# The LSTM's input products of a recurrent stack: from fp32 matmuls in its own bank to split fp32r matmuls on pairs of steps

## The chip, the cores and the metric

The kernel runs on one core of one Trainium2 chip. The metric is the device time of one execution in microseconds (us). Unless said otherwise, every time below is of one profiled execution of the kernel before. Engines: TensorE (PE; PEld is its weight load), VectorE (DVE), ScalarE (ACT), GpSimd (POOL) and SyncE (SP, which issues the DMAs).

## The reference, cut to what matters

A batch of 64 sequences of 64 steps with 256 features passes four residual layers; cond is a condition of 64x256, and the initial hidden state of every recurrent layer.

```
x = x + rnn0(x, cond)        # h = tanh(x_t @ Wx + b + h @ Wh), step after step
x = x + attention(x, cond)   # 16 heads of 64: each step attends to itself, its two
                             # neighbours in time and a relay made of cond; then @ WO + b
x = x + lstm(x, cond):
    a = x_t @ Wx + b + h @ Wh                 # Wx, Wh: 256 x 1024
    i, f, o = sigmoid(three quarters of a);  g = tanh(the last quarter)
    c = f * c + i * g;  h = o * tanh(c)
x = x + rnn3(x, cond)        # as rnn0
```

All is float32.

## The kernel before, in words

**Layout.** x lies in SBUF transposed, features on the partitions (two tiles of 128), columns of 64 sequences for each step, in a ring `X` of 32 steps. States of the recurrent layers come out of TensorE with sequences on the partitions and are turned (transposed by a matmul with the identity) before the next step.

**Slots.** The four layers run as a pipeline over `SLOTS` = 80 slots. In slot s the first RNN does step s; keys are projected for u = s - `KEYS` (u is half of the heads of one pair of steps, so a step's worth of work), scores for s - `SCORES` (5), the mixing for s - `MIX` (7), the turn of the attention's result and its split at `TURN` (8), the relay's part is added at `FOLD` (8), the output projection of four steps runs in two slots of four from `OUT` (11) on, the LSTM's input products at `LSTM_X` (13), the LSTM's step at `LSTM` (14), the second RNN at `RNN3` (16). Each engine has its list of instructions written out by hand: in each slot the same functions in the same order, joined by semaphores. An engine works its list in order, so a wait holds up all that stands behind it.

**TensorE's order in a slot**: `rnn_step` (line 687, both RNNs), `lstm_step` (line 717), `turn_rnn` (699), `project_keys` to bank ps_k, `project_queries` to ps_q, `turn_att` (768), `lstm_inputs` (line 710), `turn_lstm` (line 724), `project_out` (ps_o, in two of four slots), and the inputs of the next RNN step (680). Keys, queries and the output projection use `exact` (lines 738 to 740): each operand is split into a high part in fp32r and the rest, also in fp32r, and three matmuls (high by high, high by low, low by high) stand for one. `lstm_inputs` and `lstm_step` use plain fp32 with 64 sequences as the stationary operand, once for each half of the gates; line 710 and line 717 leave eight records of 128x512 for a slot. Both add to bank ps_lstm, which `seed_gates` (line 355, ScalarE) fills with the bias ahead, once the gates of the step before are read.

**ScalarE's order**: tanh of the RNNs (332), seed of ps_rnn, `seed_queries` (347), every second slot the exponentials, `lstm_gates` (371), `seed_gates` (355), `keep_hidden` (363), `lstm_tanh_c` (375), `keep_keys` (390: ps_k to the ring `key`), in odd slots `split_xd` (400), `split_att` (407), `keep_h2` (380: the LSTM's turned state, for the next `lstm_step`), in odd slots `split_q`.

**VectorE's order**: the LSTM cell (514, 516, 520), `add_rnn0` (531), `lstm_hidden` (525), at the first half of a pair `normalise` (541 to 549), `weigh` (559), in odd slots `split_xd` (536), `products` (577), `sum_products` (584), at the second half `shift_scores` (589, 592), `split_att` (600), `add_lstm` (613), and every fourth slot `add_attention` (607). With MIX = 7 the first halves fall on odd slots.

**GpSimd's order**: in odd slots `less_condition` (266, x - cond, which waits for add_rnn0), `weigh_relay` (281), three additions of the mixed values (286, 288, 292), `fold_relay` (300), `add_rnn3` (306), in odd slots `split_q` (271).

**SyncE** moves half of each key tile to the other half of the partitions, twice (`move_keys`, lines 211 and 212), since the keys of a pair of steps come out one above the other; the scores of step u need the move of u + 2. It also stores every four finished steps and then loads four new ones into the ring. Weights are loaded at the start to regions that aren't in use yet (wq and wk in `key`, wv in `mix`, wo in `X`) and split in slots 0, 1 and 4.

## Time and profile before

| | us |
|---|---|
| median of three runs (lowest, highest) | 778.61 (778.04, 779.26) |
| the profiled execution's own time | 780.53 |
| its span, first to last instruction | 778.7 |
| TensorE busy | 743.4 (95%) |
| VectorE busy | 571.5 (73%) |
| GpSimd busy | 417.1 (54%) |
| ScalarE busy | 338.8 (44%) |
| mean granted clock of TensorE | 0.995 |

The profiled execution is 1.92 us longer than the median; 1.8 us of its time lie outside the span. A busy share is a mean over the start, the middle and the end of the pipeline, which have different limits.

### The profile page before, as it was taken

Reading aid. Unit: us, or ns where it says so; the run is one execution under the profiler, and the core shown is the slowest. Engines: PE = TensorE matmul, PEld = TensorE weight load, DVE = VectorE, ACT = ScalarE, POOL = GpSimd, SP = SyncE. Lnnn points to the kernel's source line nnn. Section 1 sums busy time; section 2 is a strip of 40 time slices with the busy share of each in tenths; the row PEclk is TensorE's granted clock in tenths of the full one; section 3 lists DMA queues with packets and bytes.
Section 4 is the critical chain, followed back from the end, with each engine's and each line's share of the span. In section 5 each row is a group of like instructions: output and inputs, shape, how many; then the busy total and the mean of one; then the engine's idle time right before and its main releaser. Section 6 shows DMA issues by size and latency. Waiting matters only on the chain.

```text
span 778.7 us, 12141 instructions
## 1 busy us (share of the span) xinstructions
PE 743.4 (95%) x4126; PEld 447.8 (58%) x4126; DVE 571.5 (73%) x923; ACT 338.8 (44%) x799; POOL 417.1 (54%) x452
## 2 busy tenths in 40 slices
PE   5799899999999999999999999999999999998886
PEld 2466665566565656656665656566566656563533
DVE  1358988896969878788969698787889696887111
ACT  2445344444535344444444353544444443534242
POOL 0106866574656656665746566566657465556001
PEclk9999999999999999999999999999999999999998
DMA  8713111111111111112111111110111111000000
GB/s 323 256 41 93 30 28 28 29 28 42 42 29 41 41 42 36 34 29 55 28 41 42 28 40 43 41 33 23 29 42 28 40 30 28 13 15 4 11 14 14
DMA packets 21037, 35.66 MB, mean 46 GB/s; under 512 B 3440, under 2 KB 10608, under 8 KB 20336
## 3 DMA queue, kind: packets, MB, share of 16 engines
q1 hardware_dynamic: 20976, 34.88, 16.3%
q8 instruction: 34, 0.56, 0.3%
q14 instruction: 27, 0.22, 0.1%
HBM read 13.89 MB, written 4.19 MB: 23 GB/s over the span
## 4 chain that ended last, share of the span: by engine, by line
PE 89%; DVE 5%; ACT 3%; issue 1%; POOL 1%; DMA 0%; SPq 0%; POOLq 0%; DVEq 0%; ACTq 0%
PE ps_lstm L710 15%; PE ps_lstm L717 14%; PE ps_rnn L680 9%; PE ps_rnn L687 7%; PE ps_o L738 4%; PE ps_o L739 4%; PE ps_o L740 4%; PE ps_k L740 4%; PE ps_k L739 4%; PE ps_k L738 4%; PE ps_q L739 3%; PE ps_q L738 3%; PE ps_q L740 3%; PE ps_att L768 3%; PE ps_hid L699 3%; PE ps_hid L724 2%
## 5 line engine op out<-in xcount | busy, mean ns | idle before, releaser
L286 POOL TENSOR_TENSOR mix<-mix 128x512 f32<-128x512 f32 x64 | 85.1, 1330 | 132.3 <-DVE mix L559 132.2
L717 PE MATMUL ps_lstm<-lstm_wh,h 128*64 128x512 f32 x512 | 133.5, 594 | 0.0
L710 PE MATMUL ps_lstm<-lstm_wx,X 128*64 128x512 f32 x512 | 124.0, 604 | 6.1 <-ACT ps_lstm L355 6.1
L332 ACT ACTIVATE rows<-ps_rnn 128x256 f32<-128x256 f32 (+1 forms) x80 | 30.5, 381 | 208.1 <-PE ps_rnn L687 208.1
L577 DVE TENSOR_TENSOR prod<-ps_q,key 128x1536 f32<-128x1536 f32 (+1 forms) x80 | 112.9, 1428 | 2.2 <-PE ps_q L740 2.1
L559 DVE TENSOR_TENSOR mix<-ps_w,key 128x1536 f32<-128x1536 f32 (+1 forms) x80 | 113.2, 1432 | 1.2
L584 DVE TENSOR_REDUCE score<-prod 128x24 f32<-128x1536 f32 x64 | 112.2, 1753 | 2.2
L514 DVE SCALAR_TENSOR_TENSOR gates<-gates,cell 128x128 f32<-128x128 f32 x64 | 26.9, 420 | 117.3 <-ACT gates L371 117.3
L266 POOL TENSOR_TENSOR xd<-X,cond 128x256 f32<-128x256 f32 x32 | 26.3, 822 | 136.6 <-DVE X L531 136.6
L680 PE MATMUL ps_rnn<-rnn_w,X 128*64 128x256 f32 x512 | 89.1, 397 | 0.5 <-ACT ps_rnn L340 0.5
L292 POOL TENSOR_TENSOR att<-mix 128x512 f32<-128x512 f32 x64 | 82.1, 1282 | 10.8 <-POOL mix L288 10.5
L687 PE MATMUL ps_rnn<-rnn_w,hid 128*64 128x256 f32 x512 | 84.1, 383 | 0.0
L288 POOL TENSOR_TENSOR mix<-mix 128x512 f32<-128x512 f32 x64 | 82.0, 1281 | 0.0
L281 POOL TENSOR_TENSOR mix<-relay_weight,relay_d 128x512 f32<-128x512 f32 x64 | 67.4, 1052 | 19.1 <-DVE relay_weight L547 18.6
L738 PE MATMUL ps_o<-att_hi,wo_hi 128*128 128x256 f32 x256 | 74.2, 290 | 0.0
L740 PE MATMUL ps_o<-att_hi,wo_lo 128*128 128x256 f32 x256 | 71.4, 279 | 0.0
L739 PE MATMUL ps_o<-att_lo,wo_hi 128*128 128x256 f32 x256 | 71.4, 279 | 0.0
L717 PEld LDWEIGHTS ps_lstm<-lstm_wh,h 128*64 128x64 f32 x512 | 42.3, 137 | 44.4 <-issue 35.8
L710 PEld LDWEIGHTS ps_lstm<-lstm_wx,X 128*64 128x64 f32 x512 | 31.6, 136 | 53.2 <-issue 53.2
L687 PEld LDWEIGHTS ps_rnn<-rnn_w,hid 128*64 128x64 f32 x512 | 46.0, 139 | 24.5 <-issue 2.2
L380 ACT ACTIVATE h<-ps_hid 128x128 f32<-128x128 f32 x64 | 17.8, 278 | 95.9 <-PE ps_hid L724 95.9
L306 POOL TENSOR_TENSOR X<-X,hid 128x128 f32<-128x128 f32 x64 | 30.9, 483 | 53.2 <-ACT hid L363 53.2
(95 smaller groups left out, 1422.0 us busy)
## 6 DMA issues: line engine op xcount, KB each, us to landing
key<-key SPq DMA_DIRECT2D x128, 128.0 KB, 2.3
out<-X SPq DMA_DIRECT2D x16, 256.0 KB, 2.5
X<-x_in SPq DMA_DIRECT2D x8, 256.0 KB, 3.2
rnn_w<-rnn_in SPq DMA_DIRECT2D x2, 512.0 KB, 8.8
...
```

What stands on the lines that cost most here:

```text
L286: nc.gpsimd.tensor_tensor(mix[:, 0], mix[:, 0], mix[:, 1], ALU.add).then_inc(mix_pair, 1)
L292: nc.gpsimd.tensor_tensor(att[:, u % 2], mix[:, 0], mix[:, 2], ALU.add).then_inc(att_done, 1)
L559: last = nc.vector.tensor_tensor(by_head(mix[:, j:j + n]), w.unsqueeze(2).broadcast_to([P, n * HH, HEAD_DIM]), by_head(key[:, h, a:a + n]) ...
L577: last = nc.vector.tensor_tensor(prod[:, j:j + n], ps_q[:].unsqueeze(1).broadcast_to([P, n, HALF]), key[:, h, a:a + n], ALU.mult)
L584: nc.vector.tensor_reduce(score[:, u % 2, 0:J].rearrange("p j h -> p (j h)"), by_head(prod[:]), AX.X, ALU.add).then_inc(summed, 1)
L680: nc.tensor.matmul(ps_rnn[layer * N:(layer + 1) * N, 0:D], X[:, k, columns(t)], rnn_w[layer][:, 0, k], start=False, stop=False, skip_group ...
L687: last = nc.tensor.matmul(ps_rnn[layer * N:(layer + 1) * N, 0:D], hid[:, (slot + 1) % 2, k, layer * N:(layer + 1) * N], rnn_w[layer][:, 1, ...
L710: nc.tensor.matmul(ps_lstm[half * N:(half + 1) * N], X[:, k, columns(t)], lstm_wx[:, k, half], start=False, stop=False, skip_group_check=True)
L717: last = nc.tensor.matmul(ps_lstm[half * N:(half + 1) * N], h2[:, k], lstm_wh[:, k, half], start=False, stop=(k == KT - 1), skip_group_che ...
L738: nc.tensor.matmul(dst, s_hi, m_hi, start=start, stop=False, skip_group_check=True)
L739: nc.tensor.matmul(dst, s_hi, m_lo, start=False, stop=False, skip_group_check=True)
L740: return nc.tensor.matmul(dst, s_lo, m_hi, start=False, stop=stop, skip_group_check=True)
```

## The change

- The LSTM's input products are made for a pair of steps (128 columns as the stationary operand), for half of the gates in each slot, by `exact` from a split x (`x2_hi`, `x2_lo`) and a split Wx (`wx_hi`, `wx_lo`): six matmuls of 128x512 a slot in `project_gates`, in place of `lstm_inputs`. They run at `GATE_X` = 12, in the bank ps_k, which they share with the keys.
- ScalarE seeds ps_k with the bias after it has copied the keys (`seed_gate_x`; in slots without keys at the end of the slot before), makes `x2_hi` in even slots (`split_x2`; VectorE makes `x2_lo`), copies the products to SBUF in two operations of 64 partitions (`keep_gate_x`), and seeds ps_lstm from there instead of from the bias (`seed_gates`, now after `keep_gate_x` and before `keep_h2`). `lstm_step` waits for that seed.
- Scores, mixing, turn, fold and output projection come one slot sooner. LSTM, RNN3 and SLOTS stay.
- To make room, the ring of keys has 6 places instead of 8, the ring of x 24 steps instead of 32, the split queries 2 buffers instead of 3; `mix` has three places, and the relay's part goes to `att`. The two moves of a key have semaphores of their own, and the second waits for a later mixing. Wx is loaded in slot 4, over wv, and doubled and split in slot 6; Wh and the second RNN's weights are loaded in slot 7.

The diff, cut to its core:

```diff
-RING = 8
+RING = 6
 PAIRS = T // 2
-XRING = 32
+XRING = 24
 KEYS = 2
-SCORES = 5
-MIX = 7
-TURN = 8
-FOLD = 8
-OUT = 11
-LSTM_X = 13
+SCORES = 4
+MIX = 6
+TURN = 7
+FOLD = 7
+OUT = 10
+GATE_X = 12
 LSTM = 14
 RNN3 = 16
 SLOTS = T + RNN3
...
-        lstm_wx = sb("lstm_wx", [KT, 2, G])
+        wx_hi, wx_lo = sb("wx_hi", [KT, 2, G], f32r), sb("wx_lo", [KT, 2, G], f32r)
         lstm_wh = sb("lstm_wh", [KT, 2, G])
...
-        gate_bias = sb("gate_bias", [G])
+        gate_bias = sb("gate_bias", [2, G])
...
-        prod = sb("prod", [J, HALF])
-        mix = sb("mix", [J + 1, HALF])
+        weighing = sb("weighing", [2 * J, HALF])
+        prod, mix = weighing[:, 0:J], weighing[:, J:2 * J]
...
-        q_hi, q_lo = sb("q_hi", [3, KT, P], f32r), sb("q_lo", [3, KT, P], f32r)
+        q_hi, q_lo = sb("q_hi", [2, KT, P], f32r), sb("q_lo", [2, KT, P], f32r)
...
+        x2_hi, x2_lo = sb("x2_hi", [KT, P], f32r), sb("x2_lo", [KT, P], f32r)
+        gate_x = sb("gate_x", [3, G])
...
-        stage_q = by_k(key_flat[:, 3 * E * KT:])
-        stage_v = by_k(mix[:].rearrange("p j c -> p (j c)"))
-        stage_o = X[:, :, XRING * N // 2:]
+        stage_k = by_k(key_flat[:, 2 * RING * HALF - KT * E:])
+        stage_q = by_k(weighing[:].rearrange("p j c -> p (j c)")[:, 0:KT * E])
+        stage_v = stage_x = lstm_wh[:].rearrange("p k h g -> p k (h g)")
+        stage_o = [gate_x[:].rearrange("p s c -> p (s c)")[:, 0:FC * D], rnn_w[1][:].rearrange("p a k c -> p (a k c)")]
...
-        X_LOADS = [(0, 2), (2, 8), (8, 16), (16, 32)] + [(a, a + CHUNK) for a in range(XRING, T, CHUNK)]
+        ld_wx = sem("ld_wx")
+        X_LOADS = [(0, 2), (2, 8), (8, 24)] + [(a, a + CHUNK) for a in range(XRING, T, CHUNK)]
...
-        def wait_moved(eng, u):
-            eng.wait_ge(key_moved[u % 4], 32 * (u // 4 + 1))
+        def wait_moved(eng, moved, u):
+            eng.wait_ge(moved[u % 4], 16 * (u // 4 + 1))
...
                 sp.wait_ge(keys_done, u + 1)
                 wait(sp, mix_done, u - 5)
-                sp.dma_start(key[N:2 * N, h, 2 * i % RING], src[0:N]).then_inc(done, 16)
-                sp.dma_start(key[0:N, h, (2 * i + 2) % RING], src[N:2 * N]).then_inc(done, 16)
+                sp.dma_start(key[N:2 * N, h, 2 * i % RING], src[0:N]).then_inc(moved_first[u % 4], 16)
+                wait(sp, mix_done, u - 3)
+                sp.dma_start(key[0:N, h, (2 * i + 2) % RING], src[N:2 * N]).then_inc(moved_second[u % 4], 16)
...
-            sp.dma_start(stage_o, wo_in.rearrange("p (k f) c -> p k (f c)", k=KT)).then_inc(ld_wo, 16)
+            load_x(2)
+            for k in range(KT):
+                sp.dma_start(stage_o[k], wo_in[:, k * FC:(k + 1) * FC].rearrange("p f c -> p (f c)")).then_inc(ld_wo, 16)
             sp.dma_start(out_bias[:], out_bias_in).then_inc(ld_ob, 16)
...
-            sp.dma_start(lstm_wx[:], lstm_x_in).then_inc(ld_lstm, 16)
-            sp.dma_start(lstm_wh[:], lstm_h_in).then_inc(ld_lstm, 16)
             sp.dma_start(hid[:, (RNN3 + 1) % 2, :, N:2 * N], cond_in).then_inc(ld_rnn3, 16)
-            sp.dma_start(rnn_w[1][:], rnn3_in).then_inc(ld_rnn3, 16)
...
+                if slot == 4:
+                    sp.wait_ge(av_mm, 2)
+                    sp.dma_start(stage_x, lstm_x_in.rearrange("p k h g -> p k (h g)")).then_inc(ld_wx, 16)
                 if slot == 7:
-                    sp.wait_ge(wo_lo_done, 1)
+                    sp.wait_ge(wx_lo_done, 1)
+                    sp.dma_start(lstm_wh[:], lstm_h_in).then_inc(ld_lstm, 16)
+                    sp.wait_ge(wo_lo_done, KT)
                     sp.wait_ge(relay_mm, 1)
-                    load_x(3)
+                    sp.dma_start(rnn_w[1][:], rnn3_in).then_inc(ld_rnn3, 16)
...
-                wait(pool, att_done, u)
+                wait(pool, att_turned, u - 1)
                 w = relay_weight[:, h].unsqueeze(2).broadcast_to([P, HH, HEAD_DIM])
-                nc.gpsimd.tensor_tensor(by_head(mix[:, J:J + 1]), w, by_head(relay_d[:, h:h + 1]),
+                nc.gpsimd.tensor_tensor(by_head(att[:, u % 2:u % 2 + 1]), w, by_head(relay_d[:, h:h + 1]),
...
-                nc.gpsimd.tensor_tensor(mix[:, 2], mix[:, 2], mix[:, 3], ALU.add).then_inc(mix_pair2, 1)
-                wait(pool, att_turned, u - 1)
+                nc.gpsimd.tensor_tensor(mix[:, 2], mix[:, 2], att[:, u % 2], ALU.add).then_inc(mix_pair2, 1)
...
             def seed_gates(t):
                 if t == 0:
                     act.wait_ge(primed, 3)
+                act.wait_ge(gate_x_kept, 2 * (t // 2) + 2)
+                wait(act, gates_done, t)
+                nc.scalar.activation(ps_lstm[:], gate_x[:, t % 3], ACT.Copy).then_inc(gate_seeded, 1)
+
+            def split_x2(i):
+                act.wait_ge(x2_done, i // 2 + 1)
+                wait(act, gate_x_mm, 2 * i)
+                nc.scalar.activation(x2_hi[:], X[:, :, pair_columns(i)], ACT.Copy).then_inc(x2_hi_done, 1)
+
+            def seed_gate_x(v):
+
+                if v == 0:
                     act.wait_ge(ld_gate_bias, 16)
                     act.wait_ge(gate_bias_doubled, 1)
-                wait(act, gates_done, t)
-                nc.scalar.activation(ps_lstm[:], gate_bias[:], ACT.Copy).then_inc(gate_seeded, 1)
+                wait(act, keys_done, min(v + GATE_X - KEYS + 1, T))
+                wait(act, gate_x_kept, v)
+                nc.scalar.activation(ps_k[:], gate_bias[:, v % 2], ACT.Copy).then_inc(gate_x_seeded, 1)
+
+            def keep_gate_x(v):
+                i, g = divmod(v, 2)
+                if v == 0:
+                    act.wait_ge(wo_lo_done, KT)
+                act.wait_ge(gate_x_mm, v + 1)
+                wait(act, gate_seeded, 2 * i - 1 + g)
+                for s in range(2):
+                    last = nc.scalar.activation(gate_x[g * N:(g + 1) * N, (2 * i + s) % 3], ps_k[s * N:(s + 1) * N],
+                                                ACT.Copy)
+                last.then_inc(gate_x_kept, 1)
...
-                wait(act, mix_done, u - 7)
+                wait(act, mix_done, u - 5)
                 nc.scalar.activation(key[:, h, (2 * i + 1) % RING], ps_k[:], ACT.Copy).then_inc(keys_done, 1)
...
-            def double_g():
-                act.wait_ge(ld_lstm, 48)
+            def double_wx():
+                act.wait_ge(ld_wx, 16)
+                w = stage_x.rearrange("p k (h g) -> p k h g", h=2)[:, :, :, 2 * P:3 * P]
+                for k in range(KT):
+                    nc.scalar.activation(w[:, k], w[:, k], ACT.Copy, scale=2.0).then_inc(wx_doubled, 1)
+                act.wait_ge(wx_doubled, KT)
+                nc.scalar.activation(wx_hi[:].rearrange("p k h g -> p k (h g)"), stage_x, ACT.Copy).then_inc(wx_hi_done, 1)
...
-                u = step_of(slot, LSTM_X)
-                if u is not None:
-                    seed_gates(u)
+                v = step_of(slot, GATE_X)
+                if v is not None and v % 2 == 0:
+                    split_x2(v // 2)
                 keep_hidden(slot)
                 if slot == 0:
                     split_w(wk_hi[:], stage_k, ld_wk, wk_hi_done)
@@ -462,14 +508,26 @@
                 u = step_of(slot, KEYS)
                 if u is not None:
                     keep_keys(u)
+                v = step_of(slot, GATE_X)
+                if v is not None and u is not None:
+                    seed_gate_x(v)
                 i = pair_ended(slot)
                 if i is not None:
                     split_xd(i)
                 u = step_of(slot, TURN)
                 if u is not None:
                     split_att(u)
+                if v is not None:
+                    keep_gate_x(v)
+                v = step_of(slot, LSTM - 1)
+                if v is not None:
+                    seed_gates(v)
                 if t is not None:
                     keep_h2(t)
+                v = step_of(slot + 1, GATE_X)
+                if v is not None and step_of(slot + 1, KEYS) is None:
+                    seed_gate_x(v)
+                i = pair_ended(slot)
                 if i is not None:
                     split_q(i)
...
+                    double_wx()
+                if slot == 10:
+                    double_wh()
+                    double_gate_bias()
...
+            def split_x2(i):
+                dve.wait_ge(x2_hi_done, i + 1)
+                wait(dve, gate_x_mm, 2 * i)
+                nc.vector.tensor_tensor(x2_lo[:], X[:, :, pair_columns(i)], x2_hi[:].bitcast(f32),
+                                        ALU.subtract).then_inc(x2_lo_done, 1)
...
-                    wait_moved(dve, u)
+                    wait_moved(dve, moved_first, u)
                 dve.wait_ge(keys_done, u + 1)
+                wait_moved(dve, moved_second, u)
                 if i < PAIRS - 1:
-                    wait_moved(dve, u + 2)
+                    wait_moved(dve, moved_first, u + 2)
                 else:
                     dve.wait_ge(padded, 2)
                 dve.wait_ge(q_mm, u + 1)
+                if u == 0:
+                    dve.wait_ge(wq_lo_done, 1)
...
+                v = step_of(slot, GATE_X)
+                if v is not None and v % 2 == 0:
+                    split_x2(v // 2)
...
+                if slot == 6:
+                    split_w(wx_lo[:].rearrange("p k h g -> p k (h g)"), stage_x,
+                            wx_hi[:].rearrange("p k h g -> p k (h g)"), wx_hi_done, wx_lo_done)
...
-            def lstm_inputs(t):
-                if t == 0:
-                    pe.wait_ge(doubled, 1)
-                pe.wait_ge(x2_done, t // CHUNK + 1)
-                pe.wait_ge(gate_seeded, t + 1)
-                for k in range(KT):
-                    for half in range(2):
-                        nc.tensor.matmul(ps_lstm[half * N:(half + 1) * N], X[:, k, columns(t)], lstm_wx[:, k, half],
-                                         start=False, stop=False, skip_group_check=True)
-
             def lstm_step(t):
                 wait(pe, h2_done, t)
+                if t == 0:
+                    pe.wait_ge(wh_doubled, 1)
+                pe.wait_ge(gate_seeded, t + 1)
                 for k in range(KT):
                     for half in range(2):
                         last = nc.tensor.matmul(ps_lstm[half * N:(half + 1) * N], h2[:, k], lstm_wh[:, k, half],
@@ -746,10 +818,22 @@
...
+                wait(pe, gate_x_kept, min(u + KEYS - GATE_X, T))
...
+            def project_gates(v):
+                i, g = divmod(v, 2)
+                if v == 0:
+                    pe.wait_ge(wx_lo_done, 1)
+                pe.wait_ge(x2_lo_done, i + 1)
+                pe.wait_ge(gate_x_seeded, v + 1)
+                for k in range(KT):
+                    last = exact(ps_k[:], (x2_hi[:, k], x2_lo[:, k]), (wx_hi[:, k, g], wx_lo[:, k, g]),
+                                 start=False, stop=(k == KT - 1))
+                last.then_inc(gate_x_mm, 1)
...
-                u = step_of(slot, LSTM_X)
-                if u is not None:
-                    lstm_inputs(u)
+                v = step_of(slot, GATE_X)
+                if v is not None:
+                    project_gates(v)
                 if t is not None:
                     turn_lstm(t)
```

## Rows read from the trace of the kernel before

**Rows 1.** Busy time by stretches: us, PE, PEld, DVE, ACT, POOL busy, PEclk, DMA, GB/s
```profile
58.00:112.00 54.00, 49.49 (x250) 34.47 (x251) 48.30 (x66) 24.08 (x62) 40.25 (x39) 1.00 0.22 54
112.00:640.00 528.00, 528.00 (x3089) 320.01 (x3085) 431.40 (x707) 242.31 (x570) 320.96 (x344) 1.00 0.14 35
640.00:779.00 139.00, 123.34 (x622) 67.73 (x620) 70.96 (x128) 50.80 (x125) 51.27 (x60) 0.98 0.06 16
```

**Rows 2.** The waits of TensorE over the whole run (us, times, longest)
```profile
PE ps_lstm L710 <- ACT ps_lstm L355: 6.1, 7, 1.0
```

**Rows 3.** The timeline of TensorE in slots 41 and 42 (start us, us)
```profile
404.16 0.48 PE L738 MATMUL ps_k<-wk_hi,xd_hi 128*128 128x512 f32 x1
...
405.64 0.40 PE L738 MATMUL ps_q<-wq_hi,q_hi 128*128 128x512 f32 x1
...
407.56 1.94 PE L710 MATMUL ps_lstm<-lstm_wx,X 128*64 128x512 f32 x8
...
409.43 0.33 PE L724 MATMUL ps_hid<-identity,gates 128*128 128x128 f32 x1
...
411.25 0.36 PEld L717 LDWEIGHTS ps_lstm<-lstm_wh,h 128*64 128x64 f32 x4
```

**Rows 4.** The timeline of ScalarE, slots 41 to 45
```profile
402.37 0.38 ACT L332 ACTIVATE rows<-ps_rnn 128x256 f32<-128x256 f32 x1 [4.42 <-PE ps_rnn L687]
...
404.71 0.60 ACT L355 ACTIVATE ps_lstm<-gate_bias 128x512 f32<-128x512 f32 x1
...
405.86 0.59 ACT L390 ACTIVATE key<-ps_k 128x512 f32<-128x512 f32 x1
...
409.80 0.28 ACT L380 ACTIVATE h<-ps_hid 128x128 f32<-128x128 f32 x1 [1.52 <-PE ps_hid L724]
...
411.68 0.39 ACT L332 ACTIVATE rows<-ps_rnn 128x256 f32<-128x256 f32 x1 [1.30 <-PE ps_rnn L687]
...
416.81 0.58 ACT L390 ACTIVATE key<-ps_k 128x512 f32<-128x512 f32 x1
...
417.29 0.59 ACT L407 ACTIVATE att_hi<-ps_att 128x512 fp32r<-128x512 f32 x1
...
445.23 0.38 ACT L332 ACTIVATE rows<-ps_rnn 128x256 f32<-128x256 f32 x1 [4.41 <-PE ps_rnn L687]
```

**Rows 5.** The timeline of VectorE and then of GpSimd, slots 41 and 42
```profile
406.19 0.27 DVE L541 TENSOR_REDUCE total<-weight 128x16 f32<-128x64 f32 x1
...
407.12 1.76 DVE L559 TENSOR_TENSOR mix<-ps_w,key 128x1536 f32<-128x1536 f32 x1
...
408.80 0.41 DVE L536 TENSOR_TENSOR xd_lo<-xd,xd_hi 128x256 fp32r<-128x256 f32 x1
...
413.18 0.41 DVE L613 TENSOR_TENSOR X<-X,h 128x128 f32<-128x128 f32 x1
...
414.68 1.13 DVE L516 SCALAR_TENSOR_TENSOR gates<-gates 128x128 f32<-128x128 f32 x1
...
422.38 0.27 DVE L589 TENSOR_REDUCE top<-score 128x16 f32<-128x64 f32 x1
...
413.40 0.51 POOL L306 TENSOR_TENSOR X<-X,hid 128x128 f32<-128x128 f32 x1
...
414.57 1.09 POOL L281 TENSOR_TENSOR mix<-relay_weight,relay_d 128x512 f32<-128x512 f32 x1
```

**Rows 6.** The instructions of line 211, the first of the two key moves
```profile
DMA to landing us min/median/max: 2.2/2.2/7.3
```

**Rows 7.** The timeline of VectorE and TensorE in the last slots
```profile
745.43 0.29 DVE L525 SCALAR_TENSOR_TENSOR gates<-gates 128x128 f32<-128x128 f32 x1 [0.37 <-ACT gates L375]
...
746.78 0.33 PE L724 MATMUL ps_hid<-identity,gates 128*128 128x128 f32 x1
...
767.85 1.97 PE L680 MATMUL ps_rnn<-rnn_w,X 128*64 128x256 f32 x4
```

**Rows 8.** The groups of instructions by line, each form: the split of wo
```profile
L496 DVE TENSOR_TENSOR wo_lo<-X,wo_hi 128x2048 fp32r<-128x2048 f32 x1 | 2.3, 2292 | 3.2 <-ACT wo_hi L411 3.2
```

65 lines of the change are left out of this document (35 added, 30 removed).

## The prediction

> **What bounds the kernel now.** I read the busy time by stretches first [rows 1]. From 112 to 640 us TensorE is busy for all of the 528.00 us, at a granted clock of 1.00; VectorE has 431.40, GpSimd 320.96, ScalarE 242.31. Before 112 us VectorE is nearly full (48.30 of the 54 us from 58 on), and after 640 TensorE has gaps (123.34 of 139). The waits of TensorE [rows 2] say the same: what it waits for the seeding of the LSTM's bank is 6.1 us, seven times and at most 1.0; the chain of waits inside the middle stretch names none. So in the middle a matmul saved is time saved, unless a wait takes its place; at the ends I have to look at the neighbours.
>
> The unit is the slot. One lasts 9.31 us without output projection, four in a row (two with it) last 42.86, so one with it lasts 12.12 line 332 in [rows 4]. 50 slots, 14 to 63, are of this kind, 12.5 groups of four. My clock inside a slot starts at 404.71, when the gates are ready line 355 in [rows 4].
>
> **The products themselves.** Before, line 710 has TensorE from 407.56 to 409.43, when the LSTM's turn (724) starts: 1.87 us [rows 3]. The new ones are six matmuls of 128x512 on split operands, which is what the keys are: 404.16 to 405.64, 1.48 us [rows 3]. That saves 0.39 a slot, 19.5 us over 50, if nothing waits.
>
> **ScalarE's chain behind them.** Three operations come between the last gate product and the hidden state: two copies to SBUF, the seed of the LSTM's bank and only then keep_h2. The keys show 1.70 us from the first product to the copy that follows the last (404.16 to 405.86) [rows 3, 4]; so the copies start at 407.56+1.70=409.26. One of 64x512 has no row; by columns it is line 390's 0.59, and since partitions can hardly make it slower, and half of them might make it faster, its bounds are 0.3 and 0.6. I take 0.59, with a pitch of 0.48 (416.81 to 417.29) [rows 4]: end at 410.33. The seed (line 355, 0.60 [rows 4]) ends at 410.95; in the slots in which it needs only copies of the slot before it starts without waiting for these to land, some 0.14 sooner. keep_h2 (0.28) ends at 411.2, where it ended at 410.08. TensorE wants to load h2 at 411.25 now, and 0.39 sooner, 410.86, after the change [rows 3]. With 0.1 for the signal it is 0.45 late in one kind of slot and 0.3 in the other. Only slots without output projection feel it: the others have 2.81 us of projection in between. Per group of four: 4x0.39 saved, less 0.45+0.3, is 0.81, and 12.5 groups give **10 us**. At the lower bound of the copy the wait is gone (19.5 us).
>
> **The seed ahead of them.** ps_k is shared now, so ScalarE must copy the keys out, then seed. Keys copied at 405.86+0.59=406.45, seed (0.60) done at 407.08; TensorE wants it at 407.56 [rows 3, 4]. Slack 0.4 after the signal: nothing, but thin. Behind that seed in ScalarE's queue stand split_xd and split_att, needed later than they come. split_x2 (256 columns every second slot, so between line 380's 0.28 and line 390's 0.59) stands ahead of keep_hidden where seed_gates (0.60) stood: nothing.
>
> **Scores a slot sooner.** The LSTM stays at 14 and the second RNN at 16, so there are 80 slots as before; it shortens nothing. It takes a slack away: the scores now multiply keys that were projected in the same slot and moved by a DMA. Keys kept at 406.45 and 2.2 us to landing [rows 6] is 408.7. In [rows 5] VectorE is there at 409.13 (weights normalised from 406.19 to 407.12, 0.93; mixing to 408.80, 1.68; split of xd 0.33). Even slots will have the normalising and the split of x2, so the same 409.1, no wait; odd ones the split of xd alone, so 408.2, and a wait of 0.5. From there to the end of add_lstm it needs 413.59-409.13=4.46, in odd slots also the shift of the scores, two small operations like line 589's 0.27: 413.6 in even, 413.7 in odd slots, against gates due at 413.93 (404.71+9.31-0.39+0.3). VectorE is just full in slots without output projection; those with it have 2.8 us to spare. Nothing on the path, with the cover gone.
>
> SyncE's second key move now waits for the mixing of its slot; behind it stand the next slot's first move, a store and a load, none needed within the slot. The count of moves is the same, X's reloads are 10 of four steps instead of 8, hidden by three slots. The ring of 6 splits the products and the mixing in every third pair instead of every fourth, two short operations for one long, hidden by VectorE's spare time in the slots with output projection.
>
> **The start.** Until slot 14 VectorE gets one more step of scores (at most the 4.46 above) and of mixing (1.68, with 0.93 for its weights) and the split of the input weights, which is as large as wo's 2.29 [rows 8]: 9.4 us. ScalarE has the high part of the same width, about 2 us, in slot 6, in front of the next tanh. TensorE's score products (1.48) come to slot 4. VectorE idles 5.7 us between 58 and 112 [rows 1]. Bounds 0 and 9.4; I take what exceeds the idle time, 3.7, as the nearest row: **4 us** lost.
>
> **The end.** One step of scores less among the last slots: 1.5 of TensorE's time. In the slots in which only the LSTM and the RNN are left, the seed in front of the products is gone: line 710 waited 1.0 there [rows 2], and the turn began at 746.78. Now the products run early and the turn waits for new_h, ready at 745.43+0.29; it starts at 745.85, 0.93 sooner [rows 7]. keep_h2 comes as before and is in time. Seven such slots: 6.5. Against it: the last step without products comes a slot earlier. In the last slots of that kind, after an idle time, four matmuls of line 680 alone took 1.97 us [rows 7], where in the middle sixteen of both layers passed between 409.43 and 411.25 [rows 3]; the granted clock of this stretch is 0.98 [rows 1]. The recurrent product of the last step falls into that now and takes about as long again (line 710, of the same size, 1.87): 2 lost. **6 us** gained.
>
> **Sum.** 10+6-4=12 us. The profiled execution took 780.53 us (span 778.7), so 768.5; it lies 1.9 above the median 778.61. Against the median: 778.6-12=**766.6**.
>
> **Rivals.**
> First, h2 is not late: the copies of 64 rows are short. Then 9 to 10 us more are saved, 757. Against it: lines 380 and 390 in [rows 4], 0.28 for 128 columns and 0.59 for 512, both on all partitions; nothing there speaks for a price by rows.
>
> Second, the slower one: **the seed of ps_k comes late**, in the slot behind one without output projection. In [rows 4] the keys of such a slot are copied at 416.81, where 405.86+9.31=415.17 was due: 1.64 late, since the LSTM cell on VectorE was. TensorE didn't care; now it would wait 1.64-0.4=1.2 us at project_gates. Once per group: 15 us, 781.6. In both such slots: 30 us, 797. It decides from a cell that is 0.4 late, and a mean stall of 0.5 in both slots (12/25) eats the whole gain. What made it late is seen in [rows 5]: line 516 took 1.13 us while GpSimd's line 281 ran from 414.57 to 415.66. The order changes here: the weights are normalised in even slots now, in odd ones less_condition goes first and waits for add_rnn0, so line 281 can't run over the start of the cell. GpSimd's last operation of a slot ends 5.03 after the mixing (408.88 to 413.91) [rows 5]; with 0.33 more that is 414.24, against a cell at 413.93. That is 0.3 late, inside the slack of 0.4, and little inside. The Trainium skill ("SBUF — State Buffer", Who interferes with whom) says that a VectorE instruction with two SBUF inputs and a GpSimd instruction that reads SBUF exclude each other, and the second to issue blocks until the first has finished. The trace agrees: line 516, with both inputs in SBUF, ended 0.15 after line 281. By that rule the cell behind an even slot would end 0.3 late and the forecast stands; any further delay of GpSimd would be paid in full.
>
> Third, nothing measurable: some of these waits, or a start 8 us longer. 774 to 780.
>
> **Chances.** Forecast (760 to 774) 0.53; h2 in time (about 757) 0.12; seeds late once or partly, or a longer start (774 to 782) 0.2; seeds late in both, or VectorE the bound (over 782) 0.15. 0.2% is 1.6 us, about what a measurement of this kernel can tell: faster than 777.0 0.72, within 0.08, slower 0.20. The range leaves out part of both ends: 756 to 784.
>
> **What would show it.** Right: slots of about 11.7 us with output projection, 9.2 to 9.3 without; six gate products in 1.48 us; line 717's first load waiting 0.3 to 0.45 for keep_h2 there; no wait at the gate products; end slots of 6.3 us. Wrong: a wait of TensorE for the seed of ps_k, or slots without projection over 9.4 us, or 8.9.

## The result, and the profile after

The kernel after took 773.63 us (median of eight runs, 771.84 to 775.93), the kernel before, beside it on the same chip, 778.72 (778.04 to 780.68). The ratio is 0.9931, with a 95% interval of 0.9918 to 0.9945: faster by 5.1 us, where 12 were forecast. The direction was right, the gain less than half.

The profiled executions are further apart: 780.53 (span 778.7) against 772.58 (span 770.8), 7.9 us. The first lies 1.8 above its median, the second 1.1 below. The table follows these two, so its differences are not those of the medians. A slot begins with the first matmul of `turn_rnn` (line 699 before, 778 after):

| part of the span | before | after | change | forecast |
|---|---|---|---|---|
| up to slot 14 | 113.22 | 120.39 | +7.17 | +4 |
| slots 14 to 63 | 535.82 | 522.17 | -13.65 | -10 |
| from slot 64 | 129.66 | 128.24 | -1.42 | -6 |
| span | 778.7 | 770.8 | -7.9 | -12 |

Two things have to be known to read this table. The output projection came a slot sooner, and its pairs of slots now fall on slots 14 and 15, 18 and 19 and so on up to 62 and 63; before, they were 15 and 16, 19 and 20, up to 63 and 64. So slots 14 to 63 hold 26 slots with projection, where they held 25, and one such slot (12.12-9.31=2.81 us longer than one without) has moved from the end to the middle. Like with like, the middle became 16.5 us shorter, and the end 1.4 longer. And the first slot began at 13.75 us after, at 13.38 before, so from slot 0 to slot 14 the change is 6.8.

In the middle a group of four slots now lasts 41.51 us (9.00, 9.25, 11.77, 11.49 from slot 44 on, starts 434.81, 443.81, 453.06, 464.83, 476.32), where it was 42.86. The stretches of the kernel after, next to [rows 1] (us, then PE, PEld, DVE, ACT and POOL busy, PEclk, DMA share, GB/s), with two short ones from the end:

```profile
58.00:120.00 62.00, 54.10 (x277) 37.99 (x275) 57.21 (x67) 31.42 (x72) 49.05 (x47) 1.00 0.22 59
120.00:642.00 522.00, 517.02 (x3060) 355.53 (x3058) 450.41 (x750) 334.55 (x751) 326.24 (x349) 1.00 0.15 37
642.00:771.00 129.00, 105.70 (x504) 64.22 (x502) 58.31 (x118) 68.19 (x159) 40.26 (x47) 0.97 0.05 15
700.00:710.00 10.00, 7.72 (x41) 6.34 (x43) 3.29 (x7) 3.39 (x8) 2.40 (x5) 0.83 0.01 3
740.00:750.00 10.00, 9.41 (x36) 5.30 (x35) 1.44 (x5) 6.04 (x13) 0.60 (x1) 0.83 0.09 28
```

TensorE now has gaps in the middle (517.02 of 522.00), and VectorE went from 431.40 of 528 to 450.41 of 522. What TensorE waits for, over the whole run, next to [rows 2]:

```profile
PE ps_k L810 <- DVE x_lo L604: 9.1, 5, 2.5
...
PE ps_hid L796 <- DVE gates L587: 5.7, 5, 2.0
PE ps_lstm L789 <- ACT h L416: 3.1, 13, 0.2
...
PE ps_k L810 <- ACT ps_k L380: 0.7, 2, 0.5
```

The wait of `lstm_inputs` for its seed is gone. In its place stand a wait for the low part of x2, five times and up to 2.5 us, all of them after slot 64, one for the LSTM's hidden product (line 587) in the last slots, in which the gate products run early, and the small late h2.

**TensorE in slot 44**, next to [rows 3]:

```profile
437.88 0.60 PE L852 MATMUL ps_att<-identity,att 128*128 128x128 f32 x4
438.23 0.48 PE L810 MATMUL ps_k<-wx_hi,x_hi 128*128 128x512 f32 x1
...
439.48 0.39 PE L812 MATMUL ps_k<-wx_hi,x_lo 128*128 128x512 f32 x1
439.71 0.27 PE L796 MATMUL ps_hid<-identity,gates 128*128 128x128 f32 x1
439.91 1.08 PE L759 MATMUL ps_rnn<-rnn_w,X 128*64 128x256 f32 x8
440.82 1.03 PE L766 MATMUL ps_rnn<-rnn_w,hid 128*64 128x256 f32 x8
441.94 1.94 PE L789 MATMUL ps_lstm<-lstm_wh,h 128*64 128x512 f32 x8
```

The six products take 438.23 to 439.71, 1.48 us, as forecast. Both sides of them are shorter too: from the turn of att to the first product 0.35, from the LSTM's turn to the RNN 0.20. The same places before, from its timeline of TensorE, had 0.53 and 0.26:

```profile
407.03 0.60 PE L768 MATMUL ps_att<-identity,att 128*128 128x128 f32 x4
...
409.69 1.08 PE L680 MATMUL ps_rnn<-rnn_w,X 128*64 128x256 f32 x8
```

So a slot without a new wait saves 0.63 (12.12 became 11.49), not 0.39. Then the late h2: between the first matmul of line 766 and that of 789 lie 441.94-440.82=1.12 us here, 451.19-449.92=1.27 in slot 45, and 0.86 before (410.60 to 411.46): late by 0.26 and 0.41, where 0.3 and 0.45 were forecast.

**ScalarE in slots 44 and 46**, next to [rows 4]:

```profile
438.51 0.60 ACT L443 ACTIVATE att_hi<-ps_att 128x512 fp32r<-128x512 f32 x1 [0.59 <-PE ps_att L852]
439.90 1.20 ACT L389 ACTIVATE gate_x<-ps_k 64x512 f32<-64x512 f32 x2 [0.79 <-PE ps_k L812]
441.01 0.58 ACT L366 ACTIVATE ps_lstm<-gate_x 128x512 f32<-128x512 f32 x1
441.61 0.28 ACT L416 ACTIVATE h<-ps_hid 128x128 f32<-128x128 f32 x1
...
455.20 0.31 ACT L411 ACTIVATE gates<-cell 128x128 f32<-128x128 f32 x1 [0.67 <-DVE cell L582]
455.42 0.58 ACT L426 ACTIVATE key<-ps_k 128x512 f32<-128x512 f32 x1
456.03 0.60 ACT L380 ACTIVATE ps_k<-gate_bias 128x512 f32<-128x512 f32 x1
```

The chain is the one that was worked out: two copies in 1.20 us, the seed, then h2. The last three lines are of slot 46, behind an odd slot: there the seed of ps_k ends at 456.63. TensorE in that slot:

```profile
456.12 0.60 PE L852 MATMUL ps_att<-identity,att 128*128 128x128 f32 x4
...
456.77 0.47 PE L810 MATMUL ps_k<-wx_hi,x_hi 128*128 128x512 f32 x1
```

The first gate product starts 0.65 after the turn of att instead of 0.35. It is 0.3 late, once per group: the size that the second rival gave the cell behind an even slot, and far from its 1.2.

**VectorE and GpSimd in slot 45**, next to [rows 5]:

```profile
445.43 0.29 DVE L582 SCALAR_TENSOR_TENSOR cell<-gates 128x128 f32<-128x128 f32 x1
445.64 0.28 DVE L593 TENSOR_TENSOR X<-X,hid 128x128 f32<-128x128 f32 x1
446.10 0.79 DVE L587 SCALAR_TENSOR_TENSOR gates<-gates 128x128 f32<-128x128 f32 x1 [0.17 <-ACT gates L411]
...
446.00 0.74 POOL L278 TENSOR_TENSOR xd<-X,cond 128x256 f32<-128x256 f32 x1 [1.03 <-DVE X L593]
```

The hidden product (587) takes 0.79 here and 0.29 in the even slots. The overlap with GpSimd that [rows 5] showed at line 516 is gone, and there is a new one.

### The profile page after: what moved, and what is told of

It reads as the page before. It is cut to its first block, busy times and chain, and to the rows that moved or that the text cites. A ratio compares the mean times of both kernels' runs of the same rounds, so it can differ in the third digit from the quotient of the medians.

```text
span 770.8 us, 12477 instructions
## 1 busy us (share of the span) xinstructions
PE 719.1 (93%) x3998; PEld 482.9 (63%) x3998; DVE 588.9 (76%) x965; ACT 456.4 (59%) x1025; POOL 420.1 (55%) x452
## 4 chain that ended last, share of the span: by engine, by line
PE 76%; ACT 9%; DVE 8%; issue 5%; DMA 2%; SPq 0%; POOL 0%; DVEq 0%; ACTq 0%; POOLq 0%
PE ps_lstm L789 15%; PE ps_k L810 8%; PE ps_k L812 7%; PE ps_k L811 7%; PE ps_rnn L759 6%; PE ps_rnn L766 5%; PE ps_o L810 4%; PE ps_o L811 4%; PE ps_o L812 4%; PE ps_q L811 3%; PE ps_q L810 3%; PE ps_q L812 3%; PE ps_att L852 3%; PE ps_hid L778 3%; ACT gate_x L389 2%
## 5 line engine op out<-in xcount | busy, mean ns | idle before, releaser
L294 POOL TENSOR_TENSOR att<-relay_weight,relay_d 128x512 f32<-128x512 f32 x64 | 68.2, 1066 | 120.7 <-DVE relay_weight L615 113.0
L648 DVE TENSOR_TENSOR weighing<-ps_q,key 128x1536 f32<-128x1536 f32 (+1 forms) x84 | 113.4, 1370 | 8.7 <-DMA key<-key 6.0
L299 POOL TENSOR_TENSOR weighing<-weighing 128x512 f32<-128x512 f32 x64 | 86.0, 1343 | 57.4 <-DVE weighing L627 57.4
L627 DVE TENSOR_TENSOR weighing<-ps_w,key 128x1536 f32<-128x1536 f32 (+1 forms) x84 | 113.4, 1369 | 1.1
L655 DVE TENSOR_REDUCE score<-weighing 128x24 f32<-128x1536 f32 x64 | 112.2, 1753 | 2.2
L389 ACT ACTIVATE gate_x<-ps_k 64x512 f32<-64x512 f32 x128 | 76.0, 593 | 63.2 <-PE ps_k L812 62.4
L304 POOL TENSOR_TENSOR att<-weighing 128x512 f32<-128x512 f32 x64 | 83.7, 1308 | 9.5 <-POOL weighing L301 0.4
L301 POOL TENSOR_TENSOR weighing<-weighing,att 128x512 f32<-128x512 f32 x64 | 82.3, 1286 | 0.0
L810 PE MATMUL ps_k<-wx_hi,x_hi 128*128 128x512 f32 x128 | 56.5, 442 | 10.7 <-DVE x_lo L604 9.1
L778 PEld LDWEIGHTS ps_hid<-identity,rows 128*128 128x128 f32 x160 | 16.1, 140 | 72.4 <-issue 52.5
```

What stands on the lines that cost most here:

```text
L299: nc.gpsimd.tensor_tensor(mix[:, 0], mix[:, 0], mix[:, 1], ALU.add).then_inc(mix_pair, 1)
L304: nc.gpsimd.tensor_tensor(att[:, u % 2], mix[:, 0], mix[:, 2], ALU.add).then_inc(att_done, 1)
L389: last = nc.scalar.activation(gate_x[g * N:(g + 1) * N, (2 * i + s) % 3], ps_k[s * N:(s + 1) * N], ACT.Copy)
L627: last = nc.vector.tensor_tensor(by_head(mix[:, j:j + n]), w.unsqueeze(2).broadcast_to([P, n * HH, HEAD_DIM]), by_head(key[:, h, a:a + n]) ...
L648: last = nc.vector.tensor_tensor(prod[:, j:j + n], ps_q[:].unsqueeze(1).broadcast_to([P, n, HALF]), key[:, h, a:a + n], ALU.mult)
L655: nc.vector.tensor_reduce(score[:, u % 2, 0:J].rearrange("p j h -> p (j h)"), by_head(prod[:]), AX.X, ALU.add).then_inc(summed, 1)
```

## The experiments

Each kernel was timed beside the kernel before, whose medians were 778.30 to 778.97. Line numbers in the profiles of edited kernels are shifted by a few.

| | edit | us | ratio, 95% | start | group | end |
|---|---|---|---|---|---|---|
| after | | 773.63 | 0.9918-0.9945 | 120.39 | 41.51 | 128.24 |
| e1 | before, scores sooner | 782.31 | 1.0036-1.0060 | 118.22 | 42.86 | 124.55 |
| e2 | split of x2 first at the end | 763.86 | 0.9796-0.9830 | 119.52 | 41.5 | 121.96 |
| e3 | h2 ahead of the second copy | 773.10 | 0.9923-0.9948 | 119.57 | 41.5 | 129.71 |
| e4 | exponentials later | 774.08 | 0.9928-0.9962 | 119.61 | 41.5 | 130.64 |
| e5 | hidden product first | 774.19 | 0.9925-0.9962 | 120.32 | 41.6 | 130.60 |
| e6 | loads later | 774.06 | 0.9917-0.9960 | 120.19 | 41.5 | 132.49 |
| e7 | e2, e3, e5 | 764.33 | 0.9798-0.9831 | 118.96 | 41.66 | 121.03 |
| e8 | e7, e6, wo's split first | 765.07 | 0.9788-0.9832 | 119.98 | 41.65 | 122.01 |
| e9 | keys before the tanh | 788.36 | 1.0103-1.0139 | 119.55 | 42.69 | 130.69 |
| e10 | e7 and e9 | 782.63 | 1.0021-1.0054 | 117.68 | 43.02 | 117.34 |
| e11 | e2 and e9 | 777.69 | 0.9955-0.9992 | 120.11 | 42.7 | 117.49 |
| e12 | e7, VectorE's wait filled | 760.87 | 0.9735-0.9782 | 118.64 | 41.28 | 121.83 |

(start: up to slot 14; group: four slots of the middle; end: from slot 64, in us of the profiled execution. Slot 0 began at 12.65 to 13.91 us in these executions, and a fall of TensorE's clock moves a start or an end by some 1.6 us, so smaller differences of these two columns say nothing.)

**e1: the sooner scores alone**, in the kernel before.

```diff
-SCORES = 5
-MIX = 7
-TURN = 8
-FOLD = 8
-OUT = 11
+SCORES = 4
+MIX = 6
+TURN = 7
+FOLD = 7
+OUT = 10
```

> The kernel before with only the offsets of scores, mixing, turn, fold and output projection one slot sooner; ring sizes, gate products and all else as before. Theory (the sooner scores themselves cost at the start: the move of the same slot's keys ends last there): slots 0 to 14 take 4 to 6 us longer than before, the middle group of four slots stays 42.86 us, the end is about 2 to 3 us shorter; 780 to 782 us in all. Rival (the start is longer because of the split of Wx, the sooner scores are free): start within 1.5 us of before, 776 to 778.5 us.

1.0048, slower. The groups stay at 42.86 us and the start grows by 5.0 (4.5 from slot 0 on). The middle is 2.8 longer (538.63), by the moved projection slot alone, and the end 5.1 shorter, 2.8 of it by the same slot. VectorE's waits ahead of its products up to 118 us, in e1 ("issue" is a wait for nothing that the profile shows):

```profile
DVE prod L577 <- DMA key<-key: 7.8, 5, 4.1
DVE prod L577 <- issue: 2.3, 3, 1.7
```

The kernel before has no wait for a key move there. So the sooner scores are 5.0 of the 7.2 us by which the start grew (4.5 of 6.8 from slot 0 on); slot 6, in which Wx is doubled and split, has 1.1 of the rest (10.18 us, 9.09 before).

**e2: at the end, x2 split ahead of the gates and the cell**, on ScalarE and on VectorE, from slot 66.

```diff
+                v = step_of(slot, GATE_X)
+                if v is not None and v % 2 == 0 and (slot >= T + KEYS):
+                    split_x2(v // 2)
                 t = step_of(slot, LSTM)
                 if t is not None:
                     lstm_cell(t)
```

> The changed kernel, with the split of x for the gate products ahead of the LSTM's gates (ScalarE) and cell (VectorE) from slot 66 on, and nowhere else. Theory (in the slots without keys TensorE reaches the gate products before the split, which stands behind the cell): the five waits for x_lo, 9.1 us in the changed kernel, fall under 1 us, the granted clock of the last stretch rises to nearly 1, and 7 to 10 us are saved: 764 to 767 us. Rival (the late part is the seed of ps_k or the LSTM chain behind it, the split only the last of several): the waits move to the seed or to new_h, under 3 us saved, over 770.

763.86: 9.8 us below the kernel after by the medians, 7.1 by the spans. The wait and the time went as in the theory, the granted clock did not: its mean is 0.990 in the profiled execution (0.993 in that of the kernel after). The wait for x_lo is gone; slots 68, 70, 72 and 74 fall from 8.30, 13.51, 8.51 and 9.81 us to 6.58, 9.09, 6.27 and 6.27, while slot 69 grows from 7.15 to 10.44, since a wait of 2.35 us for att and a fall of the clock lie in it now. What e2 took away, in the kernel after (slot 70):

```profile
698.96 0.44 PE L778 MATMUL ps_hid<-identity,rows 128*128 128x128 f32 x2
700.65 0.66 PE L852 MATMUL ps_att<-identity,att 128*128 128x128 f32 x4 [1.25 <-POOL att L304]
702.93 0.79 PE L810 MATMUL ps_k<-wx_hi,x_hi 128*128 128x512 f32 x1 [1.63 <-DVE x_lo L604]
703.53 0.63 PE L811 MATMUL ps_k<-wx_lo,x_hi 128*128 128x512 f32 x1
703.95 0.63 PE L812 MATMUL ps_k<-wx_hi,x_lo 128*128 128x512 f32 x1
...
706.21 0.28 PE L812 MATMUL ps_o<-att_hi,wo_lo 128*128 128x256 f32 x1
```

Without keys and scores TensorE comes to the gate products 1.6 us before VectorE, which does the whole cell first, has made the low part; behind that wait the products stand 0.43 apart instead of 0.23, until 706. That is the 0.83 of the granted clock in the stretch 700 to 710: the lower of the two levels, 1.2 GHz, for a third of it.

**e3: h2 ahead of the second copy**, so that it is in time.

```diff
-                if v is not None:
-                    keep_gate_x(v)
-                v = step_of(slot, LSTM - 1)
-                if v is not None:
-                    seed_gates(v)
+                if v is not None and v % 2 == 1:
+                    keep_gate_x(v, (0,))
+                w = step_of(slot, LSTM - 1)
+                if w is not None:
+                    seed_gates(w)
                 if t is not None:
                     keep_h2(t)
+                if v is not None:
+                    keep_gate_x(v, (1,) if v % 2 == 1 else (0, 1))
```

> The changed kernel with another order on ScalarE: in even slots seed of the LSTM's bank and keep_h2 before the two copies of the gate products, in odd slots only the copy that the seed needs before seed and keep_h2. Theory (keep_h2 and the seed are late for the next recurrent product, 0.26 and 0.41 us in two of four slots): these gaps go, the group of four falls from 41.5 to 40.9 us or a little less if the seed of ps_k holds; 8 us saved over 12.5 groups, 765 to 767 us. Rival (VectorE bounds these slots, so the wait comes back at the seed of ps_k): under 3 us saved, over 770.

No gain: 773.10. The waits for h2 are gone (slots 44 and 45 last 8.69 and 9.08), and this one of TensorE has come:

```profile
PE ps_k L811 <- ACT ps_k L380: 8.3, 17, 0.8
```

The group is 41.5 as before: what slots 44 and 45 gain, slot 46 gives back (12.25 instead of 11.77).

**e4: the exponentials behind the copy of the keys**, before slot 14, so that the keys move sooner at the start.

```diff
-                if u is not None and u % 2 == 0:
+                if u is not None and u % 2 == 0 and not (slot < LSTM):
                     exponentials(u // 2)
...
+                w = step_of(slot, MIX)
+                if w is not None and w % 2 == 0 and slot < LSTM:
+                    exponentials(w // 2)
```

> The changed kernel with the exponentials behind keep_keys on ScalarE in the slots before 14. Theory (in the start, where VectorE is the bound, the exponentials wait for the scores' shift, the keys behind them are late, and the products wait for the move: two waits of 1.1 and 1.3 us): these waits go and 2 to 2.5 us are saved, 770.5 to 771.5 us. Rival (VectorE's work alone bounds the start): nothing saved, 773 to 774.

Nothing: 774.08, and VectorE's waits for a key move are 6.6 us (6.0 in the kernel after). One of them can be followed: SyncE issues this key move behind the two large loads of slot 7,

```profile
67.91 0.58 SPq L257 DMA_DIRECT2D lstm_wh<-lstm_h_in  x1
68.61 0.55 SPq L260 DMA_DIRECT2D rnn_w<-rnn_in  x1
71.36 0.47 SPq L219 DMA_DIRECT2D key<-key  x1
```

and it lands 5.5 us after its issue, where the median of these moves is 2.2. VectorE, which waits for it, goes on at 77.00:

```profile
77.00 1.82 DVE L651 TENSOR_TENSOR weighing<-ps_q,key 128x1024 f32<-128x1024 f32 x2 [1.53 <-DMA key<-key]
```

In the kernel after the same move was issued 2.9 us later (74.27), landed after 3.4, and VectorE went on at 77.80. From slot 0 on that is 64.05 us, and 64.35 in e4: the move was issued sooner, as the edit meant, and landed no sooner.

**e5: the hidden product ahead of the RNN's addition**, to take it out of GpSimd's way.

```diff
+                if t is not None:
+                    lstm_hidden(t)
                 u = step_of(slot, 0)
                 if u is not None:
                     add_rnn0(u)
                 if slot == 0:
                     split_w(wk_lo[:], stage_k, wk_hi[:], wk_hi_done, wk_lo_done)
-                if t is not None:
-                    lstm_hidden(t)
```

> The kernel after, with the hidden product (lstm_hidden) ahead of the RNN's second addition (add_rnn0) on VectorE; no work is left out. Theory: in the slots behind a projection GpSimd's xd now starts just before the hidden product and makes it 0.78 us long where it was 0.29, and the wait of the gate products for the seed of ps_k (0.29 us, once per group of four) comes from this; ahead of the addition it takes about 0.3 us again, it ends 0.4 to 0.5 us sooner in the odd slots, the group of four slots falls from 41.52 us to 41.0 to 41.3 and the time by 3 to 6 us (768 to 771). Rival: the addition that now stands behind it takes the longer time instead and its turn (the RNN's) comes late by as much, or VectorE's total sets the group: 41.4 to 41.6, time unchanged within 1 us.

The rival was right: 774.19, group 41.6. Line 587 takes 0.29 in the odd slots again, but it waits longer for the tanh of the cell, since the addition no longer fills that time. The line of that wait in the kernel after, then in e5:

```profile
DVE gates L587 <- ACT gates L411: 14.0, 64, 0.4
```

```profile
DVE gates L587 <- ACT gates L411: 24.1, 64, 0.4
```

Of what was won from GpSimd (0.5 once in two slots) most went into this wait (0.16 in each).

**e6: the loads later**, with the edit of e4.

```diff
-                if slot == 7:
+                if slot == 10:
                     sp.wait_ge(wx_lo_done, 1)
                     sp.dma_start(lstm_wh[:], lstm_h_in).then_inc(ld_lstm, 16)
...
                 if slot == 10:
-                    double_wh()
                     double_gate_bias()
+                if slot == 12:
+                    double_wh()
```

> The kernel after, with the exponentials behind the keeping of the keys before slot 14, the loads of the LSTM's recurrent weights and the RNN's second weights in slot 10 instead of slot 7, and the doubling of the recurrent weights in slot 12 instead of 10; no work is left out. Theory: of the 7.2 us that the start became longer, some are waits of VectorE for a key move that stands in the DMA engines behind 1.5 MB of loads (it landed 5.6 us after its issue); with the loads later the waits in slots 8 and 9 (1.1 to 1.5 us each) go, the start falls by 1.5 to 2.5 us. The wait in slot 4 (3.6 us) stays, since nothing there changes. Rival: the key moves of slots 8 and 9 are late from their own issue, not from the loads: the start stays at 119.6 to 120.4 us; or the loads now meet a key move of slot 11 instead and the wait moves there.

774.06, start 120.19. Of the three waits for a key move two are left, with the same 6.0 us in sum and the same longest, 3.6: the rest is one of 2.4 in place of two that were shorter.

**e7: the orders of e2, e3 and e5 together.**

> The kernel after, with three edits together: split_x2 ahead of the gates and the cell from slot 66, the second half of keep_gate_x behind keep_h2, and the hidden product ahead of the addition on VectorE; no work is left out. Theory: the end is worth 9.8 us, as it was alone, and the order of the copies, worth nothing alone since the wait came back at the seed of ps_k, is worth something once VectorE gets 0.5 us of the odd slots back: group of four at 40.7 to 41.1 us, 7 to 10 us over the middle, time 754 to 758. Rival: the end alone counts, and the group stays above 41.3 us: 762 to 764.

The rival: 764.33, no better than e2 alone. The group is 41.66, with the wait for the seed of ps_k 26 times, 10.3 us.

**e8: e7, the later loads, and wo's split ahead of the products in slot 4.**

```diff
+                if slot == 4:
+                    dve.wait_ge(wo_hi_done, KT)
+                    for k in range(KT):
+                        split_w(wo_by_k(wo_lo)[:, k], stage_o[k], wo_by_k(wo_hi)[:, k], wo_hi_done, wo_lo_done)
                 u = step_of(slot, SCORES)
                 if u is not None:
                     products(u)
```

> The three edits of e7 and the later loads of e6, and in slot 4 the split of the output projection's low parts ahead of the products instead of behind them on VectorE, so that it fills VectorE's wait for the key move there; no work is left out. Theory: the waits for key moves at the start that cost about 5 us go down to 1 to 2 us: start 115.5 to 117.5 us instead of 119.5, time 3 to 4 us below that of e7. Rival: the key move of slot 4 is not what sets the start (the weights' splits and doublings on VectorE and ScalarE are): start 118.5 to 120 us, time within 1 us of e7 less what e6 gained.

The rival again: 765.07. VectorE waits 2.8 us for key moves at the start instead of 6.1 in e7, and slot 14 begins at 119.98 against 118.96. The difference lies ahead of slot 0, which began at 13.85 and 12.75: from there to slot 14 it is 106.13 and 106.21. So filling or shortening these waits does not shorten the start; what does set it was not found.

**e9: keys copied and ps_k seeded ahead of the tanh of the cell**, on ScalarE.

```diff
-                if t is not None:
-                    lstm_tanh_c(t)
                 u = step_of(slot, KEYS)
                 if u is not None:
                     keep_keys(u)
                 v = step_of(slot, GATE_X)
                 if v is not None and u is not None:
                     seed_gate_x(v)
+                if t is not None:
+                    lstm_tanh_c(t)
```

> The kernel after, with one edit on ScalarE: the keeping of the keys and the seed of ps_k for the gate products stand ahead of the tanh of the cell instead of behind it; no work is left out. In the traces so far the key products end 0.9 to 1.3 us before the tanh of the cell (which waits for VectorE), so the seed waits for VectorE's chain without needing it. Theory: the seed then depends on TensorE alone, its wait in the slot behind the odd one (0.29 us once per group of four) goes, but the two late h2 stay (0.26 and 0.41 us): group of four 41.1 to 41.4 us, time 1.5 to 5 us below the kernel after (769 to 772). Rival: VectorE's total in the two slots without projection (18.1 to 18.8 us of unbroken work) sets the group whatever ScalarE's order: group at 41.5 as in every kernel so far, time unchanged within 1 us.

Neither: 788.36, 14.7 us slower than the kernel after, nearly all of it in the middle (535.96, group 42.69). The seed is in time, and this is TensorE's wait in its place (over the whole run; 12.7 us of it, 25 times, lie in the middle, the rest is that of the end slots, which the kernel after has too):

```profile
PE ps_k L810 <- DVE x_lo L604: 22.1, 31, 2.5
```

VectorE in the slot behind the odd one, in e9:

```profile
463.49 0.29 DVE L582 SCALAR_TENSOR_TENSOR cell<-gates 128x128 f32<-128x128 f32 x1
463.70 0.29 DVE L593 TENSOR_TENSOR X<-X,hid 128x128 f32<-128x128 f32 x1
464.53 0.29 DVE L587 SCALAR_TENSOR_TENSOR gates<-gates 128x128 f32<-128x128 f32 x1 [0.55 <-ACT gates L411]
464.74 0.42 DVE L604 TENSOR_TENSOR x_lo<-X,x_hi 128x256 fp32r<-128x256 f32 x1
```

and TensorE there:

```profile
465.22 0.50 PE L810 MATMUL ps_k<-wx_hi,x_hi 128*128 128x512 f32 x1 [0.66 <-DVE x_lo L604]
```

The tanh comes behind the copy of the keys and the seed, 0.6 us each, VectorE stands, and everything behind it on VectorE is late by as much, x_lo and the products of the scores among it. Over the run line 587 waits 59.1 us for the tanh instead of 14.0, for 64 slots; the middle became 13.8 us longer. What this shows is that a longer wait of VectorE in this chain costs time.

**e10 and e11: the same edit in e7 and in e2.**

> The kernel of e7 (split of x2 first at the end, second copy behind keep_h2, hidden product ahead of the addition) with the keys kept and ps_k seeded ahead of the tanh of the cell; no work is left out. Theory: the two waits that gave each other back, h2 and the seed of ps_k, are both gone, and the group falls from 41.5 us to 40.4 to 41.0 (four slots without a wait of TensorE: 8.69, 8.69, 11.48, 11.48 = 40.34): 6 to 14 us over the middle, time 750 to 758. Rival: VectorE bounds the two slots without projection (its chain from one to the next is unbroken but for 0.38 us per slot, and the tanh of the cell is 0.4 us later now): the wait appears somewhere else, group above 41.3 us, time 763 to 766.

> The kernel of e2 (split of x2 first at the end) with the keys kept and ps_k seeded ahead of the tanh of the cell; the orders of the copies and of the hidden product are those of the kernel after; no work is left out. Theory: the gain of e9 and that of e2 add, since one lies in the middle and one at the end: 758 to 763, group as in e9. Rival: group at 41.5, 763 to 765.

Both theories fail, and so do both rivals (up to 765 and 766): the middle takes 539.98 and 535.90 us. (The profiled execution of e10, 776.83, is the fastest of its twelve; the median is 782.63.) Their ends are the shortest of all, 117.3 and 117.5 us, with the program of e7 and of e2 in those slots; what differs is the clock. In e10 all seven stretches of 10 us from 690 to 760 have a granted clock of 1.00, and slots 76 and 77 last 6.26 and 5.08; in e2 and e7 they last 7.94 and 6.72 or 6.73, and the stretches of e2 (PE busy, PEclk, DMA share, GB/s) hold three falls:

```profile
690.00:700.00 10.00, 8.64 (x36) 0.83 0.00 1
...
740.00:750.00 10.00, 8.03 (x30) 0.83 0.00 0
750.00:760.00 10.00, 7.03 (x24) 0.83 0.00 0
```

**e12: VectorE's wait for the tanh filled**, in e7: the split of x2 between the cell and the hidden product.

```diff
                 if t is not None:
                     lstm_cell(t)
+                if v is not None and v % 2 == 0 and not (slot >= T + KEYS):
+                    split_x2(v // 2)
                 if t is not None:
                     lstm_hidden(t)
...
-                if v is not None and v % 2 == 0 and not (slot >= T + KEYS):
-                    split_x2(v // 2)
```

> The kernel of e7 with one move on VectorE, before slot 66: the split of x2 stands between the cell and the hidden product, where VectorE waits 0.38 us in every slot for the tanh of the cell, instead of behind both; ScalarE keeps the order of the kernel after (the keys behind the tanh of the cell); no work is left out. Theory: VectorE's chain through the two slots without projection bounds the group of four (e9 and e10: a tanh of the cell later by 1.3 us made each group 1.2 us longer, at unchanged work). So every 0.3 us that it does not stand still is worth 0.3 us: the split fills the wait in the even slots, the group falls by 0.2 to 0.4 us from 41.5, 3 to 5 us over the middle, time 759 to 762. Rival: the hidden product is now behind the split and the turn of the hidden state or the RNN's addition becomes late instead, or something else than VectorE holds the group: 41.5, 763 to 765.

The theory was right: 760.87 us, ratio 0.9759 (0.9735 to 0.9782), the fastest of all kernels. The wait for the tanh and TensorE's wait for the seed of ps_k, next to those of e7 (24.1 and 10.3):

```profile
DVE gates L590 <- ACT gates L410: 14.3, 38, 0.4
```

```profile
PE ps_k L815 <- ACT ps_k L380: 6.1, 15, 0.7
```

VectorE stands 9.8 us less, TensorE 4.2 less, the middle is 4.7 us shorter (523.31 to 518.63). The edit was made on e7 alone; what it is worth in the kernel after was not run.

## Why the prediction was right in its sign and wrong in its size

**The products, 0.39 a slot.** Right as a step (1.48 us), low as a price: 0.63 a slot without a new wait. The 0.18 in front of the products and the 0.06 behind them make up the rest; the prediction took the interval of the products alone. Nothing here tells why the gap in front is shorter.

**h2 late by 0.45 and 0.3.** Right: 0.41 and 0.26. The group should then have saved 4x0.63-0.67=1.85 us. It saved 1.35, because the seed of ps_k is late by 0.3 once per group and by 0.1 in slot 45 (its first gate product starts 0.45 after the turn of att, 446.88 to 447.33), and 0.1 more was not traced. Against the forecast of 0.81 per group the middle did better, 16.5 us like with like instead of 10, by two errors of opposite sign: the price of the products was too low, and the seed was put at nothing. That the output projection moves a slot of 2.81 us from the end to the middle was not in the working; it changes the two terms and not their sum.

**The seed of ps_k, "slack 0.4, nothing".** Wrong by 0.3 us once per group: the cell, on which ScalarE's tanh waits, is late in the slot behind an odd one. This is the mechanism of the second rival at a quarter of its price. Its statement that the order would keep line 281 off the cell was right, but the hidden state comes sooner to ScalarE's copy, the addition follows sooner, and GpSimd's xd (278) falls on the hidden product. The rule of the Trainium skill ("SBUF — State Buffer", Who interferes with whom) that the prediction weighed fits this too: both inputs of line 587 are in SBUF and it ended 0.15 after line 278 (446.89 and 446.74).

**"VectorE is just full in slots without output projection ... nothing on the path, with the cover gone."** The first half was the important one. By e3, e5 and e7 each wait that was taken from TensorE or VectorE in the middle came back elsewhere; by e9 time that VectorE stands still lengthens the group, and by e12 time that it no longer stands still shortens it. Together these fit one account: the group is held by VectorE's work through the two short slots, which is unbroken but for its waits for ScalarE's tanh of the cell. It rests on an edit that lengthened that wait and one that filled it. The prediction added up waits of TensorE one by one; for the three repairs of the middle that way of counting promised gains that did not come.

**The start, 4 us.** Mis-sized: 7.2 (6.8 from slot 0 on), inside the bounds of 0 and 9.4. By e1 5.0 of it (4.5) come from the sooner scores. That VectorE would wait for key moves in the early slots (6.0 us, three times, longest 3.6) was not in the working; yet e4, e6 and e8 show that these waits are not the price by themselves. What sets the start stays open.

**The end, 6 us gained.** This is the step that failed: the table shows 1.4 gained, and 2.8 of the end is the projection slot that moved to the middle, so like with like 1.4 were lost. "Now the products run early" holds for 0.93 us a slot only where x2 is ready. In slots without keys TensorE reaches the gate products before VectorE, which does the LSTM's cell first, has made x_lo: 9.1 us of waits, and behind two of them a fall of the granted clock. The working followed ScalarE's queue and new_h, and never asked when split_x2, an operation that the change adds, comes on VectorE once nothing covers it. By e2 the rest of the mechanism was sound: slots 72 to 75 last 6.27 us each, "end slots of 6.3", and the end is 7.7 us shorter than before (129.66 to 121.96); in e11, without a fall of the clock in these slots, 12.2. Of the 12.2, 2.8 are the moved projection slot, and some 1.6 the fall that the profiled execution of the kernel before has in slot 77 (6.66 us, where e1, which runs the same program in that slot, takes 5.08). The 7.8 that are left stand beside the 8.0 of the term without its last part (6.5 for the products, 1.5 for the scores). That last part, 2 us lost to the lower clock in the recurrent product of the last step, did not come in the kernel after (slots 76 and 77 last 6.25 and 5.08) and did in e2, e7 and e12 (7.94 or 7.95, and 6.72 to 6.74): it is a matter of the execution.

**The signs that were named.** Slots of 11.5 to 11.8 with projection and 9.0 to 9.25 without, the six products in 1.48, line 789 late by 0.26 and 0.41: right. No wait at the gate products: wrong, by 0.3 in the middle and by up to 2.5 at the end. So the wait for the seed of ps_k, named as a sign of being wrong, was there. End slots of 6.3: only 73, 75 and 76.
